# Routing of a mixture-of-experts block: second choices placed from the last slot in the main loop, 512-wide masks, positions by one maximum

## The chip, the cores and the metric

One core of one Trainium2 chip runs the whole kernel. The metric is the device time of one execution in microseconds (us); smaller is better. The engines are named as in the profile: PE (matrix products), DVE (vector), ACT (scalar activations), POOL (GpSimd), SP (issues DMAs).

## The reference, cut to what matters

The input is x, 8192 tokens of 512 numbers (4 sequences of 2048). Two branches work on its layer norm xn and are added to x: a windowed attention (16 heads, window 128) and a mixture of 128 experts.

```
xn = layernorm(x)
logits = xn @ wg                                  # 8192 x 128
e1 = argmax(softmax(logits)); e2 = argmax of the rest
loc1 = (tokens ahead of this one with first choice e1)
loc2 = (tokens ahead of this one with second choice e2) + counts1[e2]
v1 = loc1 < 128;  v2 = loc2 < 128                 # 128 slots for each expert
buf[e1*128 + min(loc1,127)] += xn * v1;  buf[e2*128 + min(loc2,127)] += xn * v2
yb = buf[e] @ we[e]                               # 128 experts, 512x512 each
y = g1*v1*yb[slot1] + g2*v2*yb[slot2]
out = x + attention(xn) + y
```

counts1 is the number of tokens whose first choice is that expert, so where a second choice lands is known only when all first choices are counted.

## The kernel before, in words

Three stages follow one another; only the first and the hand-over to the second are touched.

**Main loop (norm and routing).** The tokens are 64 tiles of 128 (a token in each partition), worked in 16 rounds of four tiles (`norm_body`, `repeated(..., NB, ...)`). DVE in round i first does the statistics of round i+1 (`stats`: `bn_stats` at L1010, then two square roots asked of ACT at L834, each with a Newton step on 128x4 tiles), and then routes round i (`route`): top 8 and their indices (L1048, L1051), masks of the two chosen experts (L1064, 128 wide, eight a round), the running sum `before` (L1074), positions read from PSUM with a product by the mask and a sum (L1078, L1080, 128 wide, eight a round), and the one-hot `place` (L1087) times the token's lane and tile number. ACT normalizes (`norms`, L843), copies the transposes (L851) and copies the logits twice (L861, L864). PE transposes the tiles (L602), makes logits (L611), positions (L619, L620, between its transposes) and adds to `table_ps` (L624), which ends as the list of tokens by expert and slot. POOL makes x times (1 + scale) for the residual (L426), keeps the second masks (L434), and in the first three rounds and after the last one prepares the attention weights (`split_raw`, L405 to L413, five chunks). SP stores and loads tiles; x has one buffer of four tiles.

**After the loop**, DVE takes the counts (L1109), ACT makes 64 sums of exponentials (L891), DVE finds `base2` for 64 tiles (L1121) and 64 one-hots of the second choices (L1135), PE adds them to the table (L624), and the table becomes the index list `idx_all` (L1142 to L1146).

**Experts.** 128 experts, four in flight: POOL gathers the 128 rows of an expert (L472), PE transposes (L670) and multiplies (L679), DVE copies the transposes (L1154), ACT copies the result (L903) and stores it. SP loads 1 MB of weights for each. After the last expert DVE makes gate weights and slots in a chain of 19 steps (L1166 to L1181).

**Attention** reads all that back; it takes the rest of the time and is not changed.

Of the kernel before, what the change touches and what calls it, by code (L numbers as in the profile page):

```python
# [25 lines left out]
P = 128  # L26
# [4 lines left out]
MASKED = -3.0e38  # L31

# [38 lines left out]
def telephone_moe(nc, x, g, wqkv, wo, wg, we, out):  # L71
# [9 lines left out]
    NB = NT // TB  # L81
    EB = 4
# [15 lines left out]
    with ctx:  # L98
# [27 lines left out]
        tri = early_sb("tri", [P, P], BF16)  # L126
# [3 lines left out]

        lane_tile = early_sb("lane_tile", [P, NT, 2])
        mask2_all = early_sb("mask2_all", [P, NT, E], BF16)
        gvec = early_sb("gvec", [P, KT])
        wgate = early_sb("wgate", [P, KT, E])
        x1 = early_sb("x1", [P, TB, D])
# [5 lines left out]
        ve = early_sb("ve", [P, TB])  # L141
        root = early_sb("root", [P, TB])
        rstd = early_sb("rstd", [P, TB])
        r2 = early_sb("r2", [P, TB])
        tmp4 = early_sb("tmp4", [P, TB])
        ms = early_sb("ms", [P, TB])
        comb = early_sb("comb", [P, TB])
        ir2 = early_sb("ir2", [P, NT])
        logit_all = early_sb("logit_all", [P, NT, E])
        top8 = early_sb("top8", [P, TB, 8])  # L150
        idx8 = early_sb("idx8", [P, TB, 8], U32)
        e12 = early_sb("e12", [P, 2, TB])
        l1 = early_sb("l1", [P, NT])
        l2 = early_sb("l2", [P, NT])
        e1 = early_sb("e1", [P, NT])
        e2 = early_sb("e2", [P, NT])
        loc1 = early_sb("loc1", [P, NT])
        rank2 = early_sb("rank2", [P, NT])
        base2 = early_sb("base2", [P, NT])
        loc2 = early_sb("loc2", [P, NT])  # L160
        loc4 = early_sb("loc4", [P, 2, TB])
        logit_now = early_sb("logit_now", [P, TB, E])
        mask = early_sb("mask", [P, TB, 2 * E], BF16)
        before = early_sb("before", [P, TB, 2 * E], BF16)
        place = early_sb("place", [P, TB, 2 * CAP], BF16)
        junk = early_sb("junk", [P, 4, P])
        junk2 = early_sb("junk2", [P, 4, P])
# [3 lines left out]
        junk_z = early_sb("junk_z", [P, 2, P])  # L171
        count1 = early_sb("count1", [P, E])
        ids_hi = early_sb("ids_hi", [P, CAP])
# [11 lines left out]
        rowsT, ysb = xT1, x1  # L185
# [30 lines left out]
        t_ps, logit_ps, pos_ps, table_ps, y_ps = banks[0:2], banks[2:4], banks[4:6], banks[6], banks[2:4]  # L216
# [8 lines left out]
        x_in = sems("x_in", TB)  # L225
# [6 lines left out]
        mask_made, pos_done, pos_read = sem("mask_made"), sem("pos_done"), sem("pos_read")  # L232
        place_made, table_done = sem("place_made"), sem("table_done")
        mask2_kept, base_step = sem("mask2_kept"), sem("base_step")
        count_done, place2_made, table2_done = sem("count_done"), sem("place2_made"), sem("table2_done")
        ids_made, idsT_done, idx_made = sem("ids_made"), sem("idsT_done"), sem("idx_made")
        nmax_made, z_made, gate_exp = sem("nmax_made"), sem("z_made"), sem("gate_exp")
# [25 lines left out]
        CONSTS = 11  # L263

        def apart(ins):


            return ins.wait_op(const_made, CONSTS, "sem-ge")

# [8 lines left out]
        def _(sp):  # L278
            def load_x(n, j):
                sp.dma_start(x1[:, j, :], x_rows[bass.ds(n * P, P), :]).then_inc(x_in[j], 16)  # L280

            for j in range(TB):
                load_x(j, j)
# [9 lines left out]
            def norm_body(i):  # L293
                for j in range(TB):
                    n = i * TB + j
                    wait(sp, xa_made, n + 1)
                    sp.dma_start(xa_rows[bass.ds(n * P, P), :], xa1[:, j, :]).then_inc(xa_out[j], 16)
                    wait(sp, xpx_made, n + 1)
                    sp.dma_start(xpx_rows[bass.ds(n * P, P), :], xp1[:, j, :]).then_inc(xpx_out[j], 16)
                    if not is_last(i, NB):  # L300

                        load_x(n + TB, j)

            repeated(sp, NB, norm_body)

# [58 lines left out]
        def _(pool):  # L364
            gp = nc.gpsimd
            gp.memset(ident[:, :], 0.0).then_inc(const_made, 1)
            gp.memset(tri[:, :], 1.0).then_inc(const_made, 1)
# [4 lines left out]
            gp.iota(lane_tile[:, :, 1], [[1, NT]], base=0, channel_multiplier=0, allow_small_or_imprecise_dtypes=True).then_inc(const_made, 1)  # L372
            gp.iota(lane_tile[:, :, 0], [[0, NT]], base=0, channel_multiplier=1, allow_small_or_imprecise_dtypes=True).then_inc(const_made, 1)
            gp.memset(prev_cap[:, :], -MASKED).then_inc(const_made, 1)
            gp.memset(above[:, :, :], 1).then_inc(const_made, 1)
            gp.memset(before[:, 0, :], 0.0).then_inc(const_made, 1)
# [4 lines left out]
            gp.affine_select(out=tri[:, :], in_=tri[:, :], compare_op=ALU.is_gt, fill=0.0, base=0,  # L381
# [6 lines left out]
                             pattern=[[0, 4], [1, P]], channel_multiplier=-1).then_inc(const_made, 1)  # L388

# [30 lines left out]
            def norm_body(i):  # L420

                wait(pool, factors_made, i + 1)
                for j in range(TB):

                    wait(pool, xpx_out[j], i * 16)
                    apart(gp.tensor_scalar(xp1[:, j, :], x1[:, j, :], rplus[:, j:j + 1], nbias_x[:, j:j + 1],  # L426
                                           ALU.mult, ALU.add)).then_inc(xpx_made, 1)

            def keep_masks(i):

                for j in range(TB):
                    n = i * TB + j
                    wait(pool, mask_made, n + 1)
                    gp.tensor_copy(mask2_all[:, bass.ds(n, 1), :], mask[:, j, E:2 * E]).then_inc(mask2_kept, 1)  # L434
# [6 lines left out]
            norm_body(0)  # L441

            def keep_body(i):
                if not is_last(i, NB):
                    norm_body(i + 1)
                keep_masks(i)


            EARLY_CHUNKS = 3
            for c in range(EARLY_CHUNKS):  # L450
                keep_body(c)
                split_and_load(c)
            with pool.Fori(EARLY_CHUNKS, NB - 1) as i:
                keep_body(i)
            keep_body(NB - 1)
            for c in range(EARLY_CHUNKS, KT + 1):
                split_and_load(c)
# [130 lines left out]
        def _(pe):  # L588
            mm = nc.tensor.matmul

            pe.wait_ge(const_made, CONSTS + 4)
# [4 lines left out]
            def transposes(i, j):  # L596
                n = i * TB + j
# [7 lines left out]
            def logits(i, j):  # L605
                n = i * TB + j
                wait(pe, xT_made, n + 1)

                wait(pe, logits_kept, n - 1)
                for k in range(KT):  # L610
                    ins = mm(logit_ps[j % 2][:, 0:E], xT1[:, j % 2, k, :], wgate[:, k, :], start=(k == 0), stop=(k == KT - 1))  # L611
                ins.then_inc(logits_done, 1)

            def positions(i, j):
                n = i * TB + j
                wait(pe, mask_made, n + 1)

                wait(pe, pos_read, n - 1)
                mm(pos_ps[j % 2][:, 0:2 * E], tri[:, :], mask[:, j, :], start=True, stop=False)  # L619
                mm(pos_ps[j % 2][:, 0:2 * E], ones[:, :], before[:, j, :], start=False, stop=True).then_inc(pos_done, 1)  # L620

            def table(sem_ready, sem_done, experts, i, j):
                wait(pe, sem_ready, i * TB + j + 1)
                mm(table_ps[:, 0:2 * CAP], experts, place[:, j, :], start=False, stop=True, skip_group_check=True).then_inc(sem_done, 1)  # L624

            def front(i, between):

                transposes(i, 0)
                transposes(i, 1)
                logits(i, 0)  # L630
                between(0)
                transposes(i, 2)
                between(1)
                logits(i, 1)
                between(2)
                transposes(i, 3)
                between(3)
                logits(i, 2)
                logits(i, 3)

            front(0, lambda j: None)

            def norm_body(i):
                if is_last(i, NB):
                    for j in range(TB):
                        positions(i, j)
                else:
                    front(i + 1, lambda j: positions(i, j))
                for j in range(TB):
                    table(place_made, table_done, mask[:, j, 0:E], i, j)  # L650

            repeated(pe, NB, norm_body)

            mm(pos_ps[0][:, 0:2 * E], ones[:, :], before[:, 0, :], start=True, stop=True).then_inc(count_done, 1)

            def second_body(i):
                for j in range(TB):
                    table(place2_made, table2_done, mask2_all[:, bass.ds(i * TB + j, 1), :].rearrange("p a e -> p (a e)"), i, j)

# [168 lines left out]
        def _(act):  # L828
# [16 lines left out]
            def front(i):  # L845
                for j in range(TB):
# [7 lines left out]
                    if j:  # L854
                        keep(i, j - 1)
# [467 lines left out]
```

## Time and profile before

| What | Value |
|---|---|
| median of 3 runs | 2150.59 us (2148.4 to 2151.42) |
| the profiled execution | 2149.66 us, span 2147.6 us |
| PE, DVE, ACT, POOL busy over the span | 89%, 62%, 44%, 52% |
| main loop, hand-over, experts, attention (us of the span) | 0 to 322, 322 to 386, 386 to 889, 889 to 2148 |

The profiled execution lasts 2.1 us longer than its span; sums below are made on the span and carried over. Busy shares over the whole span mix four stages: each stage has to be read by itself.

### The profile page before, as it was taken

The page shows a single profiled execution, that of the slowest core. Times are in us where ns is not written, and L with a number is a line of the kernel's source. Part 1 is how long each engine was busy: PE and PEld are TensorE (multiplying, and loading weights), DVE is VectorE, ACT ScalarE, POOL GpSimd, SP SyncE. Part 2 cuts the span into 40 slices and gives each one's busy share as a digit, 9 for nine tenths or more (in the row PEclk, how much of TensorE's full clock was granted, in tenths as well). Part 3 has the DMA queues.
Part 4 walks back from the last instruction along what each step waited for, and adds up shares of the span by engine and source line. Part 5 has one row for each costly group of instructions (what it writes and reads, how often), then busy time and mean ns, then how long its engine had stood idle before and what let it go on. Part 6 is the DMA issues. An engine that isn't in the chain of part 4 may idle for free.

```text
span 2147.6 us, 47811 instructions
## 1 busy us (share of the span) xinstructions
PE 1914.5 (89%) x14595; PEld 1366.0 (64%) x14595; DVE 1340.1 (62%) x3115; ACT 939.1 (44%) x3171; POOL 1114.5 (52%) x1279
## 2 busy tenths in 40 slices
PE   3555553899999999889999999999999999999997
PEld 3444431455555555567778777777877778777774
DVE  5888889211111111267778777777877777777775
ACT  3434435111111111155565555565555565555554
POOL 4622232322322232057676676676667676676665
PEclk7777775899999999999999999999999999999998
DMA  6644430799999999512221222212222121212111
GB/s 241 212 167 163 167 130 20 284 410 401 399 404 402 403 407 397 211 55 65 62 77 59 83 63 79 64 57 78 63 83 63 60 77 59 83 63 75 64 52 40
DMA packets 113303, 340.55 MB, mean 159 GB/s; under 512 B 14064, under 2 KB 14064, under 8 KB 96880
## 3 DMA queue, kind: packets, MB, share of 16 engines
q1 hardware_dynamic: 73504, 235.18, 29.4%
q0 software_dynamic: 21328, 71.32, 10.1%
q10 hardware_dynamic: 18432, 33.56, 4.1%
q8 instruction: 21, 0.34, 0.1%
q14 instruction: 18, 0.15, 0.0%
HBM read 256.12 MB, written 83.89 MB: 158 GB/s over the span
## 4 chain that ended last, share of the span: by engine, by line
PE 38%; issue 26%; POOL 24%; DVE 8%; ACT 1%; POOLq 1%; DMA 1%; DVEq 1%; SPq 0%; ACTq 0%
PE score_ps L679 21%; POOL probs L486 12%; PE bank L701 6%; POOL y L512 5%; POOL v_change L497 3%; PE score_ps L670 3%; POOL pT_prev L491 2%; PE score_ps L602 2%; PE score_ps L611 2%; DVE bn L1010 2%; PE bank L781 1%; PE bank L771 1%; PE bank L624 1%; PE score_ps L749 1%; DVE place L1087 1%
## 5 line engine op out<-in xcount | busy, mean ns | idle before, releaser
L955 ACT ACTIVATE probs<-merged,nmx 128x128 f32<-128x128 f32 x1024 | 399.2, 391 | 165.3 <-DVE nmx L1223 162.1
L679 PE MATMUL score_ps<-wexp,xT 128*128 128x512 f32 x1024 | 461.9, 594 | 0.0
L491 POOL TENSOR_TENSOR pT_prev<-pT_all,keep_prev 128x512 f32<-128x512 f32 x256 | 299.6, 1170 | 269.4 <-ACT pT_all L934 269.2
L1154 DVE COPY xT<-score_ps 128x512 f32<-128x512 f32 x128 | 88.5, 692 | 413.6 <-PE score_ps L670 413.6
L486 POOL TENSOR_TENSOR probs<-probs,rsum 128x512 f32<-128x512 f32 x256 | 315.9, 1234 | 34.1 <-DVE rsum L1232 34.1
L679 PEld LDWEIGHTS score_ps<-wexp,xT 128*128 128x128 f32 x1024 | 186.9, 193 | 185.0 <-issue 185.0
L701 PE MATMUL bank<-xT_hi,wqkv_hi 128*128 128x256 f32 x1024 | 298.9, 292 | 1.9 <-DVE xT_lo L1192 1.5
L701 PE MATMUL bank<-xT_lo,wqkv_hi 128*128 128x256 f32 x1024 | 288.1, 281 | 0.0
L701 PE MATMUL bank<-xT_hi,wqkv_lo 128*128 128x256 f32 x1024 | 287.6, 281 | 0.0
L934 ACT ACTIVATE pT_all<-bank 128x512 f32<-128x512 f32 x256 | 153.1, 598 | 302.4 <-PE bank L781 302.0
L903 ACT ACTIVATE x<-score_ps 128x512 f32<-128x512 f32 x128 | 76.4, 597 | 454.4 <-PE score_ps L679 454.4
L1216 DVE COPY merged<-score_ps 128x512 f32<-128x512 f32 x256 | 176.8, 690 | 84.5 <-PE score_ps L749 68.5
L701 PEld LDWEIGHTS bank<-xT_hi,wqkv_hi 128*128 128x128 f32 x1024 | 194.7, 190 | 2.5 <-DVE xT_lo L1192 1.9
L701 PEld LDWEIGHTS bank<-xT_lo,wqkv_hi 128*128 128x128 f32 x1024 | 194.5, 190 | 0.0
L701 PEld LDWEIGHTS bank<-xT_hi,wqkv_lo 128*128 128x128 f32 x1024 | 194.0, 189 | 0.0
L1221 DVE COPY_PREDICATED merged<-above,score_ps 128x512 f32<-128x512 int8 x256 | 190.0, 742 | 5.7 <-issue 0.3
L955 ACT ACTIVATION_READ_ACCUMULATOR probs<-merged,nmx 128x1 f32 x1024 | 191.5, 187 | 0.0
L749 PE MATMUL score_ps<-k_sb,q_sb 32*128 32x256 f32 x2048 | 184.2, 429 | 6.8 <-DVE merged L1221 6.8
L512 POOL DMA_INDIRECT y<-yb_rows,slot_now x128 | 129.8, 1014 | 102.7 <-POOL slot_now L510 98.0
L1223 DVE TENSOR_REDUCE nmx<-merged 128x4 f32<-128x512 f32 x256 | 175.8, 687 | 8.7
L472 POOL DMA_INDIRECT rows<-xa_rows,idx_now x128 | 125.2, 978 | 102.1 <-POOL idx_now L470 97.9
L602 PE MATMUL score_ps<-ident,xa 128*128 128x128 f32 x256 | 56.4, 375 | 135.8 <-ACT xa L843 135.8
(166 smaller groups left out, 3543.8 us busy)
## 6 DMA issues: line engine op xcount, KB each, us to landing
wexp<-in_L_ffn_we SPq DMA_DIRECT2D x128, 1024.0 KB, 7.9
yb_rows<-x ACTq DMA_DIRECT2D x128, 256.0 KB, 7.8
x<-in_L_attn_x SPq DMA_DIRECT2D x64, 256.0 KB, 4.0
xa_rows<-xa SPq DMA_DIRECT2D x64, 256.0 KB, 3.8
xpx_rows<-xp SPq DMA_DIRECT2D x64, 256.0 KB, 3.9
xa<-xa_rows SPq DMA_DIRECT2D x32, 512.0 KB, 4.8
acc<-xpx_rows SPq DMA_DIRECT2D x64, 256.0 KB, 4.7
out<-acc SPq DMA_DIRECT2D x64, 256.0 KB, 2.3
```

Source lines behind the costliest of these rows:

```text
L472: apart(gp.indirect_dma_start(rows[:, b, :], None, xa_rows[:, :], bass.IndirectOffsetOnAxis(ap=idx_now[:, b:b + 1], axis=0))).then_inc(row ...
L486: gp.tensor_tensor(part, part, rsum[:, s % 2, :].unsqueeze(2).to_broadcast([P, 4, P]), ALU.mult).then_inc(probs_scaled, 1)
L491: gp.tensor_tensor(pT_prev[:, s % 2, :], pT_all[:, s % 2, :], keep_prev[:, :], ALU.mult).then_inc(pT_made, 1)
L512: apart(gp.indirect_dma_start(y[:, a, :], None, yb_rows[:, :], bass.IndirectOffsetOnAxis(ap=slot_now[:, a, c:c + 1], axis=0))).then_inc(ar ...
L679: ins = mm(y_ps[b % 2][:, :], rowsT[:, b % 2, k, :], wexp[:, b, k, :], start=(k == 0), stop=(k == KT - 1))
L701: ins = mm(dst, a(k), b(k), start=(k == 0 and p == 0), stop=(k == KT - 1 and p == 2))
L749: ins = mm(score_ps[:, hh, 0:2 * P], q_sb[rows_h, h, grp, a * P:(a + 1) * P], k_sb[rows_h, grp, keys], start=True, stop=True, tile_positio ...
L934: sc.activation(pT_all[:, s % 2, :], pT_ps[:, :], ACT.Copy).then_inc(pT_copied, 1)
L955: ins = sc.activation(probs[:, s % 2, hh * P:(hh + 1) * P], merged[:, s % 2, hh * P:(hh + 1) * P], ACT.Exp, bias=nmx[:, s % 2, hh:hh + 1], ...
L1216: chain.did(ve_.tensor_copy(now, cur_ps))
L1221: apart(ve_.copy_predicated(now, above[:, :, :], prev_ps)).then_inc(score_read, 1)
L1223: ve_.tensor_reduce(nmx[:, s % 2, :], now, AX.X, ALU.max, negate=True).then_inc(nmx_made, 1)
```

## The change

The rounds stay four tiles, but the loop body now holds two (`for h in range(2)`, eight bodies), since x, the logits, `logit_ps` and `before` have two buffers by parity.

- **Statistics.** `1 + RMS_EPS` and `LN_EPS * RMS_EPS` are folded, so both roots come from one `Sqrt` on a 128x8 tile, followed by one Newton step on both. DVE's order in a round becomes: `spread(g+1)`, `place(g-1)`, `factors(g+1)`, `rank(g)`.
- **Masks** are two `tensor_tensor` of 128x512 a round in place of eight of 128x128. The sum of the masks moves to POOL (`count_group`, three additions, in place of L434).
- **Positions.** The diagonal of the triangular matrix holds 16384 (`tri_own`), so a token's own expert is the largest entry of its row and one `tensor_reduce` maximum on 128x512 reads four tiles (two a round in place of eight products with sums). PE adds the earlier tiles itself: five products for each choice, 1792 columns.
- **Table.** ACT multiplies the masks by the token number (`put_ids`, four 128x256 activations a round); the one-hots of the slots are two 128x512 comparisons; PE does eight products in fp32r, 128 wide. The second choices are placed from slot 127 downwards by their rank among second choices; after the loop they are added where the slot is not below the count of first choices. `base2` moves into the first 16 expert bodies, four at a time.
- **ACT.** The second copy of the logits is gone and the other is one 128x512 copy. The 64 sums of exponentials move into the rounds. ACT's order in a round: `put_ids(g-1)`, `Sqrt(g+1)`, `sums(g-1)` (`Exp`), `front(g+1)`.
- **PE's order**: `positions(g-1)`, `table(g-1)`, `front(g+1)`.
- **POOL** prepares all five weight chunks inside the first five bodies.
- **Gate weights and slots** move from after the last expert to behind the 16th of 32 expert bodies, on DVE's queue.

The core of the diff:

```diff
 # DVE, one round
-                for j in range(TB):
-                    ...
-                    for c in range(2):
-                        chain.did(ve_.tensor_scalar(mask[:, j, c * E:(c + 1) * E], iota_row[:, :], e12[:, c, j:j + 1], None, ALU.is_equal))
-                    ...
-                    ve_.tensor_tensor(before[:, (j + 1) % TB, :], before[:, j, :], mask[:, j, :], ALU.add).then_inc(mask_made, 1)
+                for c in range(2):
+                    ve_.tensor_tensor(mask[:, c, :, :], iota_row[:, :].unsqueeze(1).to_broadcast([P, TB, E]),
+                                      e12_all[:, c, now].unsqueeze(2).to_broadcast([P, TB, E]), ALU.is_equal).then_inc(mask_made, 1)
+            def place(i, h):
+                for c in range(2):
+                    wait(dve, pos_done, g * 2 + c + 1)
+                    ve_.tensor_reduce(own12_all[:, c, now], pos_ps[c][:, :].rearrange("p (j e) -> p j e", j=TB), AX.X, ALU.max).then_inc(pos_read, 1)
+                for c in range(2):
+                    ve_.tensor_tensor(onehot[:, c, :, :], iota_own[:, c, :].unsqueeze(1).to_broadcast([P, TB, CAP]),
+                                      own12_all[:, c, now].unsqueeze(2).to_broadcast([P, TB, CAP]), ALU.is_equal).then_inc(placed, 1)
 # ACT, one round
+                    if not (is_first(i) and h == 0):
+                        put_ids(*group_back(i, h))
+                    if not (is_last(i, NG) and h == 1):
+                        root_of(g + 1)
+                    if not (is_first(i) and h == 0):
+                        sums(*group_back(i, h))
+                    if not (is_last(i, NG) and h == 1):
+                        front(i, h + 1)
+            def put_ids(i, h):
+                for j in range(TB):
+                    sc.activation(mask_id[:, :, j, :], mask[:, :, j, :], ACT.Identity,
+                                  scale=token_id[:, bass.ds(g * TB + j, 1)]).then_inc(id_put, 1)
 # PE, one round
+                for c in range(2):
+                    mm(pos_ps[c][:, :], tri_own[:, :], four, start=True, stop=True)
+                    for j in range(TB - 1):
+                        mm(pos_ps[c][:, (j + 1) * E:], ones[:, :], ahead, start=False, stop=True, skip_group_check=True)
+                    mm(pos_ps[c][:, :], ones[:, :], earlier, start=False, stop=True, skip_group_check=True).then_inc(pos_done, 1)
+                    for j in range(TB):
+                        ins = mm(table_ps[:, c * CAP:(c + 1) * CAP], mask_id[:, c, j, :], onehot[:, c, j, :], start=False, stop=True,
+                                 skip_group_check=True)
 # after the loop
-            repeated(dve, NB, second_bases)
-            repeated(dve, NB, second_places)
-            repeated(pe, NB, second_body)
-            repeated(act, NB, sums)
+            late.did(ve_.scalar_tensor_tensor(ids_second[:, :], iota_row[:, :], count_own[:, 0:1], table_ps[:, CAP:2 * CAP], ALU.is_ge, ALU.mult))
+            ve_.scalar_tensor_tensor(ids[:, :], table_ps[:, 0:CAP], float(HALF), ids_second[:, :], ALU.add, ALU.add).then_inc(ids_made, 1)
 # experts
+            early_expert_body(0)
+            with dve.Fori(1, NB) as i:
+                early_expert_body(i)
...
+            with dve.Fori(NB, NE - 1) as i:
+                expert_body(i)
```

## Rows read from the trace of the kernel before

**Rows 1.** Busy time by stretch (columns: stretch, length, engines, PE clock, DMA)
```profile
96.00:309.00 213.00, 117.28 (x718) 101.35 (x718) 176.12 (x900) 88.02 (x214) 53.45 (x96) 0.74 0.51 176
322.00:378.00 56.00, 22.10 (x64) 6.63 (x64) 54.91 (x197) 30.79 (x129) 11.34 (x4) 0.50 0.05 19
386.00:888.00 502.00, 501.61 (x1532) 256.56 (x1532) 92.72 (x147) 75.83 (x127) 144.84 (x250) 1.00 0.99 391
```

**Rows 2.** Timeline of one round (start, duration, engine, line, operation; idle time before)
```profile
200.28 2.48 DVE L1010 BATCH_NORM_STATS2 bn<-x 128x6 f32<-128x512 f32 x4 [0.53 <-DVE rank L1091]
...
203.47 0.20 ACT L834 ACTIVATE root<-ve 128x4 f32<-128x4 f32 x1 [3.98 <-DVE ve L1015]
...
207.13 1.52 ACT L843 ACTIVATE xa<-x,nbias,comb 128x512 f32<-128x512 f32 x2 [1.82 <-DVE nbias L1038]
...
209.62 0.65 DVE L1056 COPY l<-top 128x4 f32 x1
...
215.20 1.95 PE L611 MATMUL score_ps<-wgate,xT 128*128 128x128 f32 x16
...
218.51 2.47 DVE L1010 BATCH_NORM_STATS2 bn<-x 128x6 f32<-128x512 f32 x4 [0.53 <-DVE rank L1091]
```

**Rows 3.** Groups of the main loop by line and shape (count, busy, mean ns)
```profile
L843 ACT ACTIVATE xa<-x,nbias,comb 128x512 f32<-128x512 f32 x64 | 50.1, 806 | 28.4 <-DVE nbias L1038 28.4
L851 ACT ACTIVATE xT<-score_ps 128x512 f32<-128x512 f32 x64 | 38.0, 594 | 25.9 <-PE score_ps L602 25.8
```

**Rows 4.** Single microseconds of that round, columns as in the first group
```profile
212.00:213.00 1.00, 1.00 (x8) 0.94 (x6) 0.96 (x5) 0.45 (x2) 0.40 (x2) 0.65 1.03 395
...
222.00:223.00 1.00, 0.00 (x0) 0.00 (x0) 0.83 (x6) 0.00 (x0) 0.00 (x0) 0.97 0.00 0
```

**Rows 5.** Timeline from the loop's end to the first expert
```profile
309.34 1.28 ACT L891 ACT_TABLE_LOAD   x1
...
321.30 0.40 PE L624 MATMUL bank<-place,mask 128*128 128x256 bf16 x1 [0.39 <-DVE place L1087]
...
327.01 0.49 ACT L891 ACTIVATE junk_z<-logit_all,nmax,ir 128x128 f32<-128x128 f32 x1 [16.39 <-DVE ga L1114]
...
329.06 4.65 DVE L1121 SCALAR_TENSOR_TENSOR junk<-iota_row,e,count 128x128 f32<-128x128 f32 x1
...
378.29 0.29 DVE L1142 TENSOR_SCALAR ids_hi<-bank 128x128 f32<-128x128 f32 x1 [0.49 <-PE bank L624]
...
386.39 1.13 PE L670 MATMUL score_ps<-ident,rows 128*128 128x128 f32 x4 [0.72 <-DMA rows<-xa_rows,idx_now]
```

**Rows 6.** Groups of the attention stage that have the new operations' shapes
```profile
L491 POOL TENSOR_TENSOR pT_prev<-pT_all,keep_prev 128x512 f32<-128x512 f32 x256 | 299.6, 1170 | 269.4 <-ACT pT_all L934 269.2
L1223 DVE TENSOR_REDUCE nmx<-merged 128x4 f32<-128x512 f32 x256 | 175.8, 687 | 8.7
L1244 DVE SCALAR_TENSOR_TENSOR acc<-y,w,acc 128x512 f32<-128x512 f32 x64 | 90.8, 1418 | 0.0
L1192 DVE TENSOR_TENSOR xT_lo<-bank,xT_hi 128x512 fp32r<-128x512 f32 x62 | 42.7, 689 | 6.6 <-ACT xT_hi L917 6.6
L921 ACT ACTIVATE q_sb<-bank 128x256 f32<-128x256 f32 x64 | 23.2, 362 | 4.9 <-PE bank L701 4.9
```

**Rows 7.** Timeline of DVE where POOL prepares weights, and starts of two rounds
```profile
47.71 2.22 DVE L1015 TENSOR_SCALAR ve<-mv 128x4 f32<-128x4 f32 x1
...
53.63 0.87 DVE L1048 MAX8 top<-logit_now 128x8 f32<-128x128 f32 x4 [0.20 <-DVE nbias L1038]
...
75.05 0.87 DVE L1048 MAX8 top<-logit_now 128x8 f32<-128x128 f32 x4 [0.20 <-DVE nbias L1038]
```

**Rows 8.** Timeline of DVE and ACT at the end of the experts
```profile
881.79 0.54 DVE L1166 RECIPROCAL ga<-zsum 128x64 f32<-128x64 f32 x1
...
886.93 0.06 DVE L1181 MEMSET tmp<- 128x4 f32 x1
...
888.05 0.60 ACT L903 ACTIVATE x<-score_ps 128x512 f32<-128x512 f32 x1 [2.84 <-PE score_ps L679]
```

More of the change, by code:

```diff
@@ L612, in logits @@
                 ins.then_inc(logits_done, 1)
[L614 to L641, printed above, removed]
-            def norm_body(i):
[L644 to L658, printed above, removed]
-            pe.wait_ge(mask2_kept, NT)
-            repeated(pe, NB, second_body)
+            def front(i, h):
+                i, h = group_in_body(i, h)
+                g = i * 2 + h
+                transposes(g, 0)
+                for j in range(1, TB):
+                    transposes(g, j)
+                    logits(g, h, j - 1)
+                logits(g, h, TB - 1)
@@ new lines, in table @@
+            def table(i, h):
+                g = i * 2 + h
+                wait(pe, id_put, (g + 1) * TB)
+                for c in range(2):
+                    wait(pe, placed, g * 2 + c + 1)
+                    for j in range(TB):
+                        ins = mm(table_ps[:, c * CAP:(c + 1) * CAP], mask_id[:, c, j, :], onehot[:, c, j, :], start=False, stop=True,
+                                 skip_group_check=True)
+                    ins.then_inc(table_done, 1)
+            front(0, 0)
@@ new lines, in norm_body @@
+            def norm_body(i):
+                for h in range(2):
+                    if not (is_first(i) and h == 0):
+                        positions(*group_back(i, h))
+                        table(*group_back(i, h))
+                    if not (is_last(i, NG) and h == 1):
+                        front(i, h + 1)
+            repeated(pe, NG, norm_body)
+            positions(NG - 1, 1)
+            pe.wait_ge(before_step, NB * 3)
+            pe.wait_ge(pos_read, NB * 2 - 1)
+            mm(count_ps[:, 0:E], ones[:, :], before[:, 0, 0, :], start=True, stop=True)
@@ L662, in _ @@
+            mm(count_ps[:, E:E + 1], before[:, 0, 0, :], ones[:, 0:1], start=True, stop=True).then_inc(count_done, 1)
+            table(NG - 1, 1)
             pe.wait_ge(ids_made, 1)
@@ new lines, in _ @@
+            root_of(0)
+            front(0, 0)
+            def norm_body(i):
+                for h in range(2):
+                    g = i * 2 + h
+                    if not (is_first(i) and h == 0):
+                        put_ids(*group_back(i, h))
+                    if not (is_last(i, NG) and h == 1):
+                        root_of(g + 1)
+                    if not (is_first(i) and h == 0):
+                        sums(*group_back(i, h))
+                    if not (is_last(i, NG) and h == 1):
+                        front(i, h + 1)
@@ L895, in _ @@
+            repeated(act, NG, norm_body)
+            put_ids(NG - 1, 1)
+            sums(NG - 1, 1)
+            act.wait_ge(gate_made, 1)
             sc.activation(gb[:, :], ga[:, :], ACT.Exp).then_inc(gate_exp, 1)
@@ L1090, in route @@
[L1090 to L1104 removed]
+                    apart(ve_.max_index(idx8[:, j, :], top8[:, j, :], logit_now[:, h, j, :])).then_inc(logits_ranked, 1)
@@ new lines, in _ @@
+            dve.wait_ge(const_made, CONSTS + SHAPED + B)
+            first = Chain(dve, stat_step, 0)
+            spread(0, 0, first)
+            factors(0, first)
+            def norm_body(i):
+                for h in range(2):
+                    g = i * 2 + h
+                    chain = Chain(dve, stat_step, (g + 1) * STATS)
+                    if not (is_last(i, NG) and h == 1):
+                        spread(i, h + 1, chain)
+                    if not (is_first(i) and h == 0):
+                        place(*group_back(i, h))
+                    if not (is_last(i, NG) and h == 1):
+                        factors(g + 1, chain)
+                    rank(i, h)
```

442 lines of the change are left out of this document (210 added, 232 removed).

## The prediction, made before the changed kernel ran

> **What bounds the kernel now.** I read the busy table by stretches first, since the stages have different limits. In the attention and expert stages PE is busy nearly all the time; the change hardly touches them. In the main loop DVE is busy 176 of 213 us and no other engine more than 117, and in the hand-over DVE is busy 55 of 56 us with PE at 22 [rows 1]. Next the timeline of one round: statistics start at 200.28 and again at 218.51, a round of 18.2 us; ACT starts to normalize only at 207.13, after DVE's chain of small factor steps, and PE then works till 217.15 while DVE routes the round before [rows 2]. So DVE is the queue that sets the round, and ACT and PE wait for its factors. The rounds in which POOL prepares weights are longer: 53.63 to 75.05, 21.4 us, with a small DVE step of 2.22 us [rows 7]. Last the hand-over: PE's last table product of the loop is at 321.30, the list of tokens is taken up at 378.29 and the first full expert starts at 386.39 [rows 5]. The loop and the hand-over are 386.4 us of the span; everything I forecast lies there, but for one stall in the experts.
>
> **DVE's round after.** Statistics: 2.48 us and about 0.8 for the aggregates and two adds, 3.3. `place`: two maxima on 128x512 at 0.69 and two comparisons. The trace has no `tensor_tensor` of 128x512 on two SBUF operands; the nearest rows are the subtraction from PSUM, 0.69, and the three-operand step on SBUF, 1.42 [rows 6]. I take 0.69, since the operation is the same and the rest of the 1.42 belongs to another instruction and a busy POOL; 1.42 stays as the upper bound. With two waits, 2.9 us. `factors`: from the root at 203.47 to the normalization at 207.13 two Newton passes took 3.7 us [rows 2]; one pass and the rest is half, 1.9. `rank`: the eight top-8 and index instructions took 2.4 us (207.13 to the copies at about 209.6), two copies 0.3, two masks 1.4 at 0.69 each and waits: 4.1. To this I add 1.0, because such a copy today runs 0.65 us where its neighbours take 0.16: it stands behind POOL's instructions [rows 2]. Sum 13.2 us in place of 18.2. If the four comparisons cost 1.42 each it is 16.1.
>
> **PE's round after.** Front: four tiles of transposes and logits. Today PE's part runs from 207.13 (start of the normalization) to 217.15, 10.0 us [rows 2], and holds eight position products of 256 columns, 0.21 us each at 1.2 GHz and 0.11 at 2.4; two at the low and six at the high level are 1.1 us. The front alone is 8.9 us, with the first half at 1.2 GHz: the granted clock is 0.50 until 212 and full from 213 [rows 4]. Positions become 2 x 1792 columns, 1.5 us at 2.4 GHz; the table's eight products about as much. PE fills some 11 us a round and is no bound.
>
> **ACT's round after, the new bound.** ACT runs everything in one order, and its `front` depends tile by tile on PE, so this queue closes a ring: front 8.9; the 128x512 copy of the logits 0.6 and its hand-over 0.1 [rows 3]; `put_ids`, four of 128x256, between 0.36 without a pointer operand [rows 6] and 0.57 (0.36 plus the 0.21 by which L843 is over L851 for two pointers, rows 3), so 0.47 for one, less 0.09 of overlap each (two L843 take 1.52, not 1.61): 1.6; then `Sqrt`, 0.2 [rows 2]; then four sums at 0.48, with the accumulator read 2.0 [rows 5]. And the tables: today one table load stands in front of the first `Exp`, 1.28 us [rows 5], and none inside a round. Now a round has one `Sqrt` and then `Exp`, so two loads, 2.6 us. Sum: 8.9 + 0.7 + 1.6 + 0.2 + 2.0 + 2.6 = 16.0 us. DVE with 13.2 has 2.8 us of slack in it: maxima and comparisons (2.9, after the positions) end 3.6 us after the front's last product, about when ACT reaches `Sqrt` (3.6), and the factors are ready 1.2 us later, while ACT still loads and sums for 3.3. The two kept logits buffers and the two x buffers should take the other waits away.
>
> **The clock** could help: PE is idle about 3.7 us a round (ACT's loads and sums), where today it is idle for most of the time from 217.15 to the next front. In this round the clock was still full till just before 223 [rows 4], over 4 us after the last product. So in some rounds it may stay at 2.4 GHz, and such a round is 1.5 us shorter (the front's first half at double speed, as far as it is not waiting for ACT). I leave the sum at 16.0 and keep 14.5 for the range.
>
> **The table rule.** The trace shows 1.28 us for the load and cannot show more, because ACT waits for DVE behind it [rows 5]. The Trainium skill, page "ScalarE: Activation LUTs", section "What ACT_TABLE_LOAD costs", gives the same 1283 ns and adds about 1380 ns of drain for every switch, and advises to do all functions of one set before switching. By that a round would be 18.8 us and the sum 2082; this speaks against the new order, and no run here shows the drain.
>
> **The loop.** The first front starts near 11 us as today, the second after it near 22, the third near 37 (no table loads yet before it, then one); its last product is at 46. Thirteen more rounds of 16.0 give 254. POOL's five weight chunks now all lie in the loop; today such a round is 3.2 us longer [rows 7, 2], and with 2.8 us of DVE slack I charge 1.2 each: 6 us, bounds 0 and 16. Front 15 ends at 260.
>
> **After the loop.** DVE places round 14 (3.5), ranks round 15 (4.1), PE makes its positions at 1.2 GHz, DVE takes maxima and comparisons: 12.3 us; last table products 1.1; then the same steps as today from 378.29 to 386.39, 8.1, and one more, 0.2. First full expert at 260 + 21.7 = 281.7. Gone are the 64 bases and 64 one-hots, 327 to 378, in which DVE also stood 4.65 us in one instruction behind POOL [rows 5]; the bases return in the experts, 0.35 us each, four per 15.6 us, under PE's work. If that cover were gone they cost 22 us.
>
> **Experts.** PE sets 3.9 us an expert, 128 in 502 us [rows 1]. The gate chain took 5.2 us for 19 steps at the end, and hid there: it ended at 886.99, before the last result was copied at 888.65 [rows 8]. So moving it gains nothing. In the middle it has 22 steps, 6.2 us; with the four bases, 7.6 us on DVE's queue behind the copy for expert 63, and the copy for expert 64 waits behind them. PE has two experts, 7.8 us, less 1.1 till DVE is free and 0.7 for the copy: a stall of about 1.2 us, once; 0 and 6 bound it.
>
> **Sum.** 386.4 - 281.7 = 104.7 less, 1.2 more: 103.5. 2149.7 - 103.5 = 2046.2 us for an execution like the profiled one, which is 0.9 us under the median of the runs, within their spread. Forecast 2046.
>
> **The rivals.**
> 1. *A switch costs more than its load.* For: nothing today follows a load at once. Against: the load began 0.1 us after the last copy, with no gap ahead of it. If the engine stands as long again, a round is 18.6 us: +33, 2079. (By the page above, 2082.) Chance 0.12.
> 2. *The loads are hidden or fewer, or the clock stays high*, and DVE is the bound at 13.2 plus waits, 13.8 us: 13 x 2.2 = 29 less, 2017. For: the load at 309.34 ran ahead of its wait; against: ACT, not the wait, is late here. Chance 0.14.
> 3. *DVE stays the bound*, since its 512-wide comparisons cost 1.42 and stand behind POOL. DVE would be at 16.1 plus 1.5: a round of 17.6, +21, 2067. For: 0.65, 2.22 and 4.65 us where 0.16 to 0.35 is usual [rows 2, 7, 5]. The Trainium skill, page "GPSIMD Engine Reference", section "Specifications", says the same of DVE instructions with two SBUF inputs, and the trace agrees in those rows. Chance 0.13.
> 4. *Slower than before*: DVE held behind POOL in every round. It decides from a round of 16.0 + 103.5/13 = 24.0 us, that is 10.8 us of standing. POOL is busy 53 of 213 us today, 4.6 a round [rows 1]; with three additions on masks, 1.2 us for 128x512 and half for each of the others [rows 6], it is at most 7. All of it standing makes DVE's round 20.2, +55. For a slower kernel the five weight chunks would have to cost over 10.7 us each on top, 2155. Chance 0.02.
> The forecast itself (ACT's ring at 15 to 17 us) has 0.58; 0.01 is left for no change.
>
> **The numbers.** Cases 1 to 3 end at 2079, 2017, 2067. The forecast's own range is 2030 to 2060 (rounds of 14.8 to 17.0). The range for 8 in 10 takes in most of all three: 2018 to 2080. Within 0.2% (4 us) is what a measurement of this kernel can't tell from no change. Faster 0.97, same 0.01, slower 0.02.
>
> **What would show it.** ACT, not DVE, without idle time in a round, but for its waits for PE's transposes and logits; two table loads of 1.28 us between `put_ids` and the next front; a round near 16 us; PE's first product of a round waiting for ACT's normalization; DVE idle before its first maximum, waiting for positions, and before the reciprocal, waiting for the root. PE's first full expert near 282 us, and one gap of 1 to 2 us near the 65th expert. Wrong, if DVE is busy over 90% of a round (case 3), if the time from load to next ACTIVATE is over 0.2 us (case 1), or if there are no loads in the rounds (case 2).

## The result, and the profile after

The changed kernel takes 2050.82 us, the median of 4 runs (2049.17 to 2052.4), beside 2150.86 us for the kernel before (4 runs, 2148.4 to 2151.42): a ratio of 0.9537, with a 95% interval of 0.952 to 0.9553. The forecast was 2046, in a range of 2018 to 2080. The profiled execution took 2051.44 us with a span of 2049.7, which is 97.9 us less than before; the forecast had 103.5. In the lines below, square brackets give the idle time of the engine before an instruction and what ended it, as in [rows 2].

First the busy time by stretch, as in [rows 1]: rounds of the loop, and the experts.

```profile
118.00:254.00 136.00, 88.71 (x528) 78.09 (x536) 102.32 (x326) 99.61 (x197) 69.03 (x66) 0.76 0.54 186
290.00:790.00 500.00, 498.47 (x1526) 254.61 (x1525) 109.98 (x277) 75.82 (x127) 143.72 (x247) 1.00 0.99 392
```

In the loop DVE is busy 102.3 of 136 us, 75%, where it was 83% [rows 1], and ACT has risen from 41% to 73%. No engine is full, so it has to be an order of work, within one engine or across several, that sets the round. The timeline of ACT through one round shows which:

```profile
168.12 0.60 ACT L862 ACTIVATE logit_now<-score_ps 128x512 f32<-128x512 f32 x1 [1.38 <-PE score_ps L624]
168.61 1.69 ACT L890 ACTIVATE mask_id<-mask,token_id 128x256 fp32r<-128x256 bf16 x4
170.32 1.28 ACT L866 ACT_TABLE_LOAD   x1
171.62 0.21 ACT L866 ACTIVATE root<-ve 128x8 f32<-128x8 f32 x1
171.84 1.28 ACT L900 ACT_TABLE_LOAD   x1
173.14 0.49 ACT L900 ACTIVATE junk_z<-logit_now,nmax,ir 128x128 f32<-128x128 f32 x1
...
175.06 1.50 ACT L855 ACTIVATE xa<-x,nbias,inv 128x512 f32<-128x512 f32 x2
177.23 0.60 ACT L879 ACTIVATE xT<-score_ps 128x512 f32<-128x512 f32 x1 [0.66 <-PE score_ps L615]
...
184.57 0.60 ACT L862 ACTIVATE logit_now<-score_ps 128x512 f32<-128x512 f32 x1 [1.39 <-PE score_ps L624]
...
186.81 1.28 ACT L866 ACT_TABLE_LOAD   x1
...
251.93 1.28 ACT L866 ACT_TABLE_LOAD   x1
```

After the copy at 168.12 no line has idle time in brackets until 177.23; the only waits in the round are for PE's products of its own front. That is the ring that the forecast described. DVE and PE wait for it:

```profile
168.83 1.45 DVE L1094 TENSOR_REDUCE own_all<-bank 128x512 f32 x2 [1.20 <-PE bank L649]
172.02 0.20 DVE L1042 RECIPROCAL inv<-root 128x8 f32<-128x8 f32 x1 [0.54 <-ACT root L866]
171.03 1.17 PE L658 MATMUL bank<-onehot,mask_id 128*128 128x128 f32 x8 [1.56 <-DVE onehot L1098]
175.99 1.98 PE L615 MATMUL score_ps<-ident,xa 128*128 128x128 f32 x8 [3.79 <-ACT xa L855]
```

The one wait the other way, PE's 1.56 us for `onehot`, is for the table products, on which ACT doesn't wait in its round. PE then stands for 3.79 us before the first transpose, and the granted clock falls while it stands (columns as in [rows 1]; 0.50 is the 1.2 GHz level, 1.00 the 2.4 GHz level):

```profile
174.00:175.00 1.00, 0.00 (x0) 0.00 (x0) 0.90 (x7) 1.00 (x6) 1.00 (x3) 0.78 0.00 0
175.00:176.00 1.00, 0.01 (x1) 0.02 (x1) 1.00 (x7) 1.00 (x4) 1.00 (x2) 0.50 0.00 0
181.00:182.00 1.00, 1.00 (x9) 1.00 (x9) 0.86 (x6) 0.52 (x1) 1.00 (x1) 0.81 0.97 324
182.00:183.00 1.00, 1.00 (x11) 1.00 (x10) 0.78 (x2) 0.41 (x1) 0.92 (x2) 1.00 1.07 408
```

Then the end of the loop and the start of the experts, the counterpart of [rows 5]: the last front, the last table products, the index list, the first full expert.

```profile
264.03 2.01 PE L624 MATMUL score_ps<-wgate,xT 128*128 128x128 f32 x16
277.42 1.94 PE L658 MATMUL bank<-onehot,mask_id 128*128 128x128 f32 x8 [1.05 <-DVE onehot L1098]
280.79 0.29 DVE L1135 CAST idx_all<-bank 128x128 int32<-128x128 f32 x1 [0.31 <-PE bank L681]
287.76 1.13 PE L688 MATMUL score_ps<-ident,rows 128*128 128x128 f32 x4 [0.80 <-DMA rows<-xa_rows,idx_now]
```

The first full expert starts at 287.76, 98.6 us earlier than at 386.39 [rows 5]. The loop gives 42 of these (last table product 321.7 to 279.4), the hand-over 56 (64.7 to 8.4). The forecast divided them into 48 and 56.

### The profile page after: what moved, and what is told of

Same layout as the page of the kernel before. It is cut to its first block, busy times and chain, and to the rows that moved or that the text cites. A ratio compares the mean times of both kernels' runs of the same rounds, so it can differ in the third digit from the quotient of the medians.

```text
span 2049.7 us, 46100 instructions
## 1 busy us (share of the span) xinstructions
PE 1908.7 (93%) x14613; PEld 1379.1 (67%) x14628; DVE 1252.8 (61%) x2462; ACT 976.4 (48%) x3133; POOL 1137.6 (56%) x1265
## 4 chain that ended last, share of the span: by engine, by line
PE 41%; POOL 26%; issue 25%; ACT 4%; DVE 2%; POOLq 1%; DMA 1%; ACTq 0%; DVEq 0%; SPq 0%
PE score_ps L697 21%; POOL probs L499 13%; PE bank L719 6%; POOL y L525 5%; PE score_ps L624 4%; POOL v_change L510 3%; PE score_ps L688 3%; POOL pT_prev L504 2%; PE score_ps L615 2%; PE bank L799 1%; PE bank L789 1%; PE score_ps L767 1%; POOLq L39 1%; POOL slot_now L523 1%; ACT mask_id L890 1%
## 5 line engine op out<-in xcount | busy, mean ns | idle before, releaser
L799 PE MATMUL bank<-ident,probs 128*128 128x128 f32 x1024 | 169.4, 288 | 3.3 <-POOL probs L499 3.3
```

What stands on the lines that cost most here:

```text
L799: ins = nc.tensor.transpose(pT_ps[:, hh * P:(hh + 1) * P], probs[:, s % 2, hh * P:(hh + 1) * P], ident[:, :])
```

## The experiments

Each is compared with the kernel before on the same chip, and the ratio (with its 95% interval in brackets) is to that. Experiments 5 to 8 ran on another chip than the rest; the kernel before took 2149.65 us there and 2149.91 to 2149.96 on the other, so times may be compared across the two. The changed kernel stands at 2050.82 us throughout. "First expert" is the start of the first full one, 287.76 in the changed kernel.

**1. Are the table loads and ACT's ring what sets the round?** The exponentials in ACT's `sums` become `Identity`, with the same operands and duration (0.48 us each): this leaves out the exponentials, so no table is switched in a round.

```diff
-                    sc.activation(junk_z[:, j, :], logit_now[:, h, j, :], ACT.Exp, ...
+                    sc.activation(junk_z[:, j, :], logit_now[:, h, j, :], ACT.Identity, ...
```

> The changed kernel, with the 64 sums of exponentials computed with Identity in place of Exp (same operands, same accumulator; so the exponentials are left out, and the gate weights with them). No table load is left inside a round. If ACT's ring with its two loads sets the round (16.3 us in a plain round of the changed kernel), ACT falls to 13.7 and DVE becomes the bound near 14.2: 13 rounds x 2.1 us = 27 us less, 2024 us (2015 to 2035). If DVE, standing behind POOL, sets the round, nothing changes: 2051 us.

Measured: 2034.39 us (2032.91 to 2035.06), ratio 0.9461 [0.9445, 0.9476]: 16.4 us faster than the changed kernel; the first expert starts at 269.70. So the loads are on the path. But 27 us less was expected (2024, with a range of 2015 to 2035 that holds the result), and the timeline shows where the gain ends:

```profile
196.75 0.19 ACT L866 ACTIVATE root<-ve 128x8 f32<-128x8 f32 x1
...
199.52 1.52 ACT L855 ACTIVATE xa<-x,nbias,inv 128x512 f32<-128x512 f32 x2 [0.67 <-DVE nbias_x L1053]
```

ACT now waits for DVE's factors (28.7 us over the loop's `xa` instructions). From one `Sqrt` to the next, rounds without a weight chunk take 13.6 to 14.6 us, about 2 less than in the changed kernel. The rounds in which DVE stands behind a chunk gain nothing: 18.1, 18.8, 17.6, 18.5 and 17.0 us for 17.7, 18.0, 17.6, 17.6 and 16.7. There DVE is the next bound, right behind ACT, and that is why only 16 of the 27 us came.

**2. The same question with nothing left out.** The sums of exponentials move into the first 16 expert bodies; ACT keeps a second copy of the logits for them.

```diff
 # ACT, one round
-                    if not (is_first(i) and h == 0):
-                        sums(*group_back(i, h))
+                sc.activation(logit_all[:, bass.ds(g * TB, TB), :], logit_ps[h][:, :], ACT.Copy)
 # ACT, experts
+            def early_expert_body(i):
+                expert_body(i)
+                sums(i)
```

> The changed kernel, with the sums of exponentials taken out of the rounds and put behind the first 16 expert bodies on ACT, four sums a body; the logits are kept by a second 128x512 copy a round (0.5 us), and the gate chain follows the 17th expert body. ACT's ring loses two loads (2.6 us) and the sums (1.9 us) and gains 0.5: 12.3 us. If the ring set the round, DVE is now the bound at 13.2 us and its waits, 13.8: 13 x 2.5 = 33 us less, 2018 us (2008 to 2030), with all exponentials hidden under PE in the experts. If DVE set it before, no gain: 2051. If the sums disturb the experts (ACT is busy 15% there), each body would be longer than 15.6 us and the gain would be given back in part.

Measured: 2032.38 us (2031.41 to 2033.55), ratio 0.9453 [0.9437, 0.9469]: 18.4 faster, first expert at 267.96. DVE's statistics in the last rounds start at these times:

```profile
189.31 2.47 DVE L1034 BATCH_NORM_STATS2 bn<-x 128x6 f32<-128x512 f32 x4 [0.27 <-DVE mask L1088]
...
203.20 1.29 DVE L1034 BATCH_NORM_STATS2 bn<-x 128x6 f32<-128x512 f32 x2 [0.51 <-DVE mask L1088]
```

A round of 13.9 us, then (216.51, 229.96) 13.3 and 13.4: close to the 13.8 that the prediction gave for a loop bound by DVE. About 1 us of it is DVE's wait for positions, which experiment 7 takes away. The result is outside the expected range (2018, 2008 to 2030). The five bodies (two rounds each, from statistics to statistics) with a weight chunk last 32.4, 33.0, 33.5, 32.3 and 30.4 us, on average 5.6 more than two plain rounds, since DVE no longer has slack to hide POOL. So with the loads and sums out of ACT's ring the kernel gains 18 us and not 32, as long as POOL's long instructions stay.

**3. What was in the hand-over?** The kernel before, without second choices after the loop: this leaves out the bases and the placements of the second choices.

```diff
-            repeated(dve, NB, second_bases)
+            late.did(ve_.memset(base2[:, :], 0.0))
-            repeated(dve, NB, second_places)
-            repeated(pe, NB, second_body)
```

> The kernel before, leaving out the 64 bases (zero instead), the 64 one-hots of the second choices and their products: what the hand-over stretch is worth alone. If the 56 us from 322 to 378 were all DVE's, 56 us less: 2095. If POOL's last two weight chunks, which end at 333.6 us, then hold back the first gather, the first full expert starts near 333.6 + 6.6 = 340 instead of 386, 46 us less: 2105. I expect the second. The loop would then have brought the rest of the 100 us.

Measured: 2113.75 us (2112.71 to 2116.53), ratio 0.9832 [0.9815, 0.9848]: 36.2 less than the 2149.91 of that comparison. The first full expert starts at 340.43, 46.0 earlier and as expected, but the time is 9 us over the expected 2105, since 11 of the 46 (35.0 less by the spans) are lost again:

```profile
340.43 1.13 PE L669 MATMUL score_ps<-ident,rows 128*128 128x128 f32 x4 [0.66 <-DMA rows<-xa_rows,idx_now]
...
357.22 0.24 ACT L894 ACTIVATE gb<-ga 128x64 f32<-128x64 f32 x1
357.36 0.57 ACT L902 ACTIVATE x<-score_ps 128x512 f32<-128x512 f32 x1
358.08 6.52 PE L678 MATMUL score_ps<-wexp,xT 128*128 128x512 f32 x8 [7.77 <-ACT x L902]
```

PE stands 7.8 us for a result buffer, since ACT copies results only after its 64 sums, and then works at the low clock (6.52 us for products that take 3.60 elsewhere). Before, the sums ran under DVE's placements. So the change had to take the bases and placements, the sums and the weight chunks (POOL is busy with them till 333.1 here) out of the hand-over together; the bases and placements alone were worth 36 of its 56 us.

**4. What does the low clock cost?** 30 needless products of 256 columns on zeros, written to the bank of the counts (which is filled only after the loop) behind each round's table products.

```diff
                         table(*group_back(i, h))
+                        for _ in range(30):
+                            mm(count_ps[:, 0:2 * P], zeros[:, 0:P], zeros[:, :], start=True, stop=True)
```

> The changed kernel, with 30 needless bf16 products of 128x256 on a free bank behind the table products of each round (3.2 us at 2.4 GHz), so that PE works while ACT loads tables and sums. If the ring through ACT and PE sets the round and its first half runs at 1.2 GHz only because PE stood still, the granted clock stays at 1.00, the front is 1.5 us shorter and the time is about 20 us less: 2031 us (2025 to 2040). If DVE sets the round, nothing changes: 2051. If the products are in the way of the front, slower than 2051.

Measured: 2036.43 us (2035.36 to 2036.57), ratio 0.9471 [0.9455, 0.9487]: 14.4 faster with more work, inside the expected range (2031, 2025 to 2040). By windows over the loop (102 to 223 us), the granted clock is 0.94 for 0.76:

```profile
102.35:222.60 120.25, 99.00 (x734) 83.80 (x732) 99.28 (x300) 90.89 (x181) 70.91 (x65) 0.94 0.63 216
```

The pairs of table loads now stand 14.5 us apart in two plain rounds (160.81 to 175.33, 193.05 to 207.56), which is the warm round that the prediction worked out and did not count on; the last three rounds take 14.5, 15.3 and 14.5 us for 16.9, 15.3 and 16.2. The rounds with a weight chunk gain only about 0.5 us (17.25, 17.35 and 17.10 for 17.71, 17.97 and 17.55), and so the whole stays under 20 us.

**5. What do the weight chunks cost, and which part of it?** POOL's weight instructions of 1536 and 2048 columns become three or four of 512.

```diff
-                gp.tensor_copy(hi, part).then_inc(raw_rounded, 1)
+                for a in range(count):
+                    gp.tensor_copy(hi[:, a * D:(a + 1) * D], part[:, a * D:(a + 1) * D]).then_inc(raw_rounded, 1)
```

The scaling and the subtraction are split in the same way. In the changed kernel DVE and POOL stand like this in a round with a chunk:

```profile
147.54 3.40 DVE L1033 TENSOR_SCALAR ve<-mv 128x4 f32<-128x4 f32 x1
152.57 2.55 DVE L1098 TENSOR_TENSOR onehot<-iota_own,own_all 128x512 fp32r<-128x512 f32 x2
155.63 2.79 DVE L1044 SCALAR_TENSOR_TENSOR tmp<-inv 128x8 f32<-128x8 f32 x1
146.76 4.16 POOL L414 TENSOR_SCALAR wexp<-wexp,gvec 128x1536 f32<-128x1536 f32 x1
154.66 3.75 POOL L422 TENSOR_TENSOR wqkv_lo<-wexp,wqkv_hi 128x1536 fp32r<-128x1536 f32 x1
```

A step of 0.16 us on 128x4 numbers, begun at 147.54, ends at 150.94, with POOL's instruction at 150.92; the one begun at 155.63 ends at 158.42, with POOL's at 158.41.

> The changed kernel, with POOL's weight preparation in pieces of 512 columns in place of 1536 or 2048 (the same work, instructions of about 1.2 to 1.5 us in place of 1.5 to 4.5). If a DVE instruction that is held behind POOL waits for the end of the POOL instruction under way, it now waits at most 1.5 us, and the rounds with weight preparation (17.7 us in the changed kernel) come down to the plain 16.3: 5 x 1.3 = 6 us less, 2045 us. If DVE is slowed in proportion to POOL's busy time, nothing changes, 2051, or it is longer by the extra starts on POOL.

Measured: 2047.05 us (2045.11 to 2049.81), ratio 0.9521 [0.9508, 0.9534], 3.8 faster than the changed kernel. The ranges of runs and the intervals overlap, and in the profiled executions 1.3 us of the difference is there at the second `Sqrt` (19.36 for 20.65), before POOL's first weight instruction at 43.9. The eight rounds that hold the chunks last 16.9 us on average for 17.1, and not the plain 16.3 that was expected. So the size isn't shown here, and it is small. The hold itself is plain in the groups of the loop: the first of the two steps on `mv`, 16 times, in the changed kernel

```profile
L1033 DVE TENSOR_SCALAR ve<-mv 128x4 f32<-128x4 f32 x16 | 16.9, 1057 | 0.5
```

and with short POOL instructions:

```profile
L1037 DVE TENSOR_SCALAR ve<-mv 128x4 f32<-128x4 f32 x16 | 3.8, 239 | 0.6
```

13 us less busy time on DVE give at most 4 us less in the whole, since ACT sets the round.

**6. And where DVE sets it?** Edits 2 and 5 together.

> The kernel with the sums of exponentials in the expert bodies, and POOL's weight preparation in pieces of 512 columns. There two rounds with a chunk last 33 us and two plain ones 27: with DVE as the bound a chunk costs 6 us, 30 in all. If held instructions wait for the end of POOL's instruction, the pieces bring a chunk's cost to 2: 20 us less than 2032, 2012. If it is the busy time of POOL that counts, 2032.

Measured: 2020.84 us (2018.08 to 2024.58), ratio 0.9401 [0.9387, 0.9415]: 11.5 less than edit 2 alone, and here the ranges are 7 us apart. The other 9 of the 20 expected stay. DVE's 512-wide comparisons still stand behind POOL (0.76 and 0.77 us on average, where the masks take 0.69 in edit 2 alone); that this is all of the 9 us isn't shown.

**7. Edits 2, 5 and needless products**, 12 in front of the table products and 12 behind.

> As the run with the sums moved and short POOL instructions, with 12 needless products of 128x256 before and 12 behind the table products of a round, so that PE hardly stands still. DVE waits about 1 us a round for the positions, which come after a front whose first half runs at 1.2 GHz. If the granted clock stays at 1.00 that wait goes: 13 x 1 us less than that run, near 2000 us. If the products lie in the way of the table or the front, no gain or a loss.

Measured: 2011.33 us (2010.36 to 2012.04), ratio 0.9354 [0.934, 0.9369]: 9.5 less than 6, and 11 over the "near 2000" that was expected, of which 9 were missing already in 6. DVE's wait for positions is gone in the plain rounds at the end, which take 12.4 us for 13.7:

```profile
202.43 2.47 DVE L1044 BATCH_NORM_STATS2 bn<-x 128x6 f32<-128x512 f32 x4 [0.27 <-DVE mask L1098]
205.60 1.29 DVE L1110 TENSOR_REDUCE own_all<-bank 128x512 f32 x2
...
214.69 2.47 DVE L1044 BATCH_NORM_STATS2 bn<-x 128x6 f32<-128x512 f32 x4 [0.21 <-DVE mask L1098]
```

So 12.4 us is DVE's own round, and what experiment 2 had above it at the end (13.3 and 13.4) was waiting for PE, whose granted clock is 0.87 on average there (209.06 to 236.20, 0.50 in part of each front) and 1.00 here (194.75 to 219.73). That the clock was worth less here than in 4 (9.5 for 14.4) may come from PE's front being no longer all of the path, or from fewer products (24 for 30); no run separates the two.

**8. and 9. The expert weights loaded one body later**, on top of 6 and on top of 7. In the changed kernel the second front waits three times for a store (3.0 us in all), while 3 MB of expert weights are being loaded:

```profile
24.47 0.81 ACT L855 ACTIVATE xa<-x,nbias,inv 128x512 f32<-128x512 f32 x1 [1.08 <-DMA xa_rows<-xa]
```

```diff
-            for b in range(EB - 1):
-                load_expert(b, b)
...
+            norm_body(0)
+            for b in range(EB - 1):
+                load_expert(b, b)
```

> As the run with the sums moved and short POOL instructions, with the first three expert weight loads (3 MB) issued behind the first two rounds' stores in place of ahead of them. In the changed kernel ACT waits 3.0 us in round 1 for the stores of xa to land behind these loads, and DVE waits for x. Without it some 3 us less than that run, 2009 us. If the 3 MB then lie in the way of rounds 2 and 3, nothing is won.

> All four edits together: sums of exponentials in the expert bodies, POOL's weight instructions 512 wide, 24 needless products a round, expert weights loaded after the first body. Base: 2011.3 us with the first three edits. Theory 1: the early fronts wait 3 us for their stores to be done because 3 MB of expert weights stand in the transfers; with the loads a body later these waits are gone and, since nothing else holds the early rounds, they are paid in full: 2008 (2006 to 2010), and no row with xa waiting for a DMA of xa_rows. Theory 2: DVE sets the early rounds too (statistics, weight chunks), so the waits lie in its shadow: 2011, within 1 us. If the later loads make the first expert wait for its weights, the time is above 2013.

Measured on top of 6: 2017.56 us (2016.74 to 2022.4), ratio 0.9382 [0.9367, 0.9396], 3.3 less for the 3 expected; on top of 7: 2008.98 us (2006.87 to 2011.14), ratio 0.9346 [0.9332, 0.936], 2.4 less (here across the two chips), as its first theory had it (2008, 2006 to 2010). The waits for `xa_rows` are gone in both traces. The ranges overlap in both, so 2 to 3 us is likely and its size isn't shown. Of all kernels this last one is the fastest: 42 us under the changed kernel.

**10. The gate chain back behind the last expert**, in the changed kernel.

```diff
-            dve.wait_ge(z_made, NT)
-            ...
             with dve.Fori(NB, NE - 1) as i:
                 expert_body(i)
             expert_body(NE - 1)
+            dve.wait_ge(z_made, NT)
+            ...
```

> The changed kernel with the 22 steps of the gate weights and slots moved back behind the last expert on DVE's queue. Theory: in the middle they hold DVE past the time when PE wants the copy of the 65th expert and cost 1.5 us there; at the end they end ahead of the last result's copy, as in the kernel before, and cost nothing: span 1.5 us shorter, no product of L697 waiting for DVE over 1 us in the middle of the experts. Rival: at the end the chain with its 22 steps (6.2 us) now ends later than the last copy and starts the attention later, by up to 3 us: no change or slower by 1 to 3 us.

Measured: 2049.51 us (2048.52 to 2049.87), ratio 0.953 [0.9517, 0.9543]; 1.3 less, with overlapping ranges, and a span 1.7 us shorter, for the 1.5 expected. The trace decides. In the changed kernel the 65th expert waits once:

```profile
541.35 3.70 PE L697 MATMUL score_ps<-wexp,xT 128*128 128x512 f32 x8 [1.53 <-DVE xT L1151]
```

and with the chain at the end PE's expert products wait for nothing, and the chain ends at 788.47, just as the last result is copied:

```profile
L697 PE MATMUL score_ps<-wexp,xT 128*128 128x512 f32 x1024 | 461.4, 593 | 0.0
```

```profile
788.40 0.07 DVE L1199 MEMSET tmp<- 128x8 f32 x1
788.58 0.60 ACT L930 ACTIVATE x<-score_ps 128x512 f32<-128x512 f32 x1 [2.84 <-PE score_ps L697]
```

## Why the prediction was right, point by point

- **Who bounds the round: right.** ACT's ring, with two loads of 1.28 us in it; experiments 1 and 2 took the loads out and the time followed. The measured ring from 168.12 to 184.57 is 16.45 us: copy and `put_ids` 2.2 (2.3 predicted), loads and `Sqrt` 2.8 (2.8), sums 1.9 (2.0), front 9.5 (8.9). The front is the term that was mis-sized: its first 6 us run at the low clock, where the prediction had half of it. Its hope that the clock might stay high in some rounds didn't come true: in each of the 14 fronts from the third on, the granted clock is 0.50 for the first 3 us of PE's products.
- **Rounds: 0.3 us long each.** The loads before `Sqrt` stand at 186.81 and 251.93 with three between: 16.28 us a plain round for 16.0, as the mean of 16.7, 16.9, 15.3 and 16.2. Thirteen rounds give 3.6 us.
- **Weight chunks: right, 1.3 us for 1.2.** From the load at 50.16 to the one at 186.81 eight rounds take 17.08 us on average; against 16.28 that is 6.4 us for five chunks (the first began at 45.32, the last at 180.80). Without ACT's ring above it a chunk is 5.6 us on average (experiment 2): DVE's slack in the ring pays for the rest. The prediction took 1.2 from bounds of 0 and 16 without working it out, so the hit on its size is partly luck.
- **Early rounds: 2 us not foreseen.** The third front began at 38.86 for 37. 0.6 of it is there at the second front (22.57 for 22); the rest lies in the round with 3.0 us of waits for stores. With 3.6 for the rounds and 0.4 for the chunks this is the 6 us by which front 15 ended late (266.05 for 260).
- **After the loop: right.** 21.7 us from the last front to the first full expert were predicted, and 266.05 to 287.76 is 21.7. The parts are each within 0.5 us and cancel: 11.8 for 12.3 to the end of DVE's comparisons (277.87), 1.5 for 1.1 to the last table product. But the prediction named only the bases and the placements as what was gone from there. Experiment 3 shows that they were 36 of 56 us, and that the sums and the weight chunks lay hidden beside them.
- **Prices on DVE: right for both comparisons alone, low for one beside POOL.** The masks took 0.69 us as in the nearest row, and so does `onehot` in a plain round (1.28 for two at 170.20); its average is 0.92, because POOL's weight chunks fall on it (2.55 for two at 152.57):

```profile
L1098 DVE TENSOR_TENSOR onehot<-iota_own,own_all 128x512 fp32r<-128x512 f32 x32 | 28.0, 917 | 0.0
L1082 DVE TENSOR_TENSOR mask<-iota_row,e_all 128x512 bf16<-128x512 f32 x32 | 20.7, 687 | 3.6 <-DVE l_all L1075 3.5
```

- **Experts: 1.5 us for 1.2**, once, at the 65th, as placed; experiment 10 took it away. The prediction's own terms (7.6 of DVE's queue against 7.8 less 1.1 and 0.7) give 1.6.
- **The rivals.** 1 (a switch costs more than its load) falls: the load ends at 173.12 and the next instruction starts at 173.14, and so, within 0.02 us, after 27 of the 28 loads (the first of all waits for data). The 1.28 us agree with the Trainium skill, page "ScalarE: Activation LUTs", section "What ACT_TABLE_LOAD costs"; its drain of 1380 ns doesn't appear in this kernel, and the measurement decides. 2 (DVE the bound at 13.8) didn't happen, but was what stood next: it came, near that number, when the sums were moved. Its terms were off both ways: DVE's own round is 12.4 (experiment 7) for 13.2, of which 1.0 was for standing behind POOL, and its waits are about 1 us for 0.6, so the match of the sum is partly luck. 3 (comparisons at 1.42) didn't happen. 4 neither: a round is far from 24 us, though POOL did hold DVE, for up to 3.4 us at a time. Under rival 3 the prediction set its rows of 0.65, 2.22 and 4.65 us beside a statement on two SBUF inputs; only the 4.65 is such an instruction, the copy and the step on `mv` have one tensor input.

The sum 97.9 for 103.5 is thus 6 us less in the loop: the front of each round sized 0.6 us short, partly made up by the other terms, and a wait for stores that was not in the sum.

## What to carry to other kernels

Read the order of work on each engine as a ring, not only its busy share: here no engine was much over 75% busy in the loop, and ACT's queue, with the products that its front waits for, explained the time of a plain round to 2%. When a serial stage is to be removed, look for what else runs under it, since that work becomes the path once its cover is gone. And ask what stands next behind the bound: an edit on the second engine gave at most 4 us while ACT led and 11 us after ACT was relieved.

## What was not expected of the hardware

- A table load of 1.28 us is all that a switch costs: of the 28 loads, 27 have the next instruction within 0.02 us of their end, and 27 start within 0.03 us of the end of the instruction before.
- A DVE instruction can be held until POOL's instruction ends, to within 0.02 us: 3.40 us for 128x4 numbers beside 4.16 us of POOL. It needn't be one with two full inputs. POOL instructions of a third the length gave back most of the waiting (1057 to 239 ns on average for that step), with POOL's work the same.
- 30 needless products a round, which have no effect on any result, made the kernel 14 us faster, since PE's granted clock over the loop rose from 0.76 to 0.94.
